# Four stage changes in a four-layer cross-attention kernel: router logits by column groups, a folded adapter loss, a later norm turn, and an early load of heads

### Which function is being tuned?

```python
# layers 0 and 3, router of 8 experts (top 1, top 2)
probs = softmax(x @ Wr)                       # x [2048, 256], Wr [256, 8]
# layer 1, adapter: one of 8 discriminators per sequence
inv_var = 1.0 / (sigma * sigma)               # [8, 256]
losses = (m2 @ inv_var.T - 2 * m1 @ (mu * inv_var).T + sum(mu * mu * inv_var, axis=1)) / D
idx = argmin(losses)                          # picks down_W, up_W, conv_W
# layer 2: attention of 16 heads on 64 context keys, then a low-rank MLP
# layer 3: causal-masked self-attention of 16 heads of width 32, then
x_out = x + o @ li1_w + li1_b
out = x_out + gelu(ln(x_out) @ li2_w + li2_b) @ li3_w + li3_b
```

### What does the change do?

Both routers hold the router weights four times side by side and make the logits of the four quarters of the tokens in four groups of 32 partitions of one bank; one copy takes the whole bank, and four full turns give logits in another order of tokens and experts, which VectorE reads through another view. The adapter's loss multiplies and sums the two mean terms on VectorE, and TensorE sums over partitions with a matrix of ones: two products for the constant term ahead of time and one for the rest. In the narrow stage the norm turns of steps 3 and 4 move behind the turns of the probabilities and the next queries, on TensorE and ScalarE. The heads of the first two pairs are loaded during self-attention, when the first sequence's heads are written, to a place of their own; pairs 2 to 5 are no longer held back by a buffer.

```diff
+QUARTERS = T // 512
+def route_products(core, wr, ready):
+    nc, ps = core["nc"], core["ps"]
+    for dc in range(DC):
+        for g in range(QUARTERS):
+            last = nc.tensor.matmul(ps[32 * g:32 * (g + 1), 0, :], wr[:, dc].rearrange("p n e -> p (n e)"),
+                                    core["xt"][:, dc, g * 512:(g + 1) * 512], start=(dc == 0), stop=(dc == DC - 1))
+    last.then_inc(ready, 1)
+def turn_logits(core, raw, ready):
+    for k in range(512 // P):
+        last = core["nc"].tensor.transpose(core["ps"][:, 4, k * P:(k + 1) * P], raw[:, k * P:(k + 1) * P],
+                                           core["ident"][:, :])
+    last.then_inc(ready, 1)
+def logits_of(core):
+    return core["ps"][:, 4, :].rearrange("p (k g x) -> p g k x", k=4, g=QUARTERS)[:, :, :, 0:E]
...
-        wr, gb, s1, s2 = carve([P, DC, E]), None, None, None
-        loads = [(wr[:, :, :], a[router].rearrange("(c p) e -> p c e", p=P))]
+        wr, gb, s1, s2 = carve([P, DC, QUARTERS, E]), None, None, None
+        loads = [(wr[:, :, n, :], a[router].rearrange("(c p) e -> p c e", p=P)) for n in range(QUARTERS)]
...
-                for g in range(T // 512):
-                    for dc in range(DC):
-                        last = nc.tensor.matmul(ps[0:E, g, :], wr[:, dc, :], core["xt"][:, dc, g * 512:(g + 1) * 512],
-                                                start=(dc == 0), stop=(dc == DC - 1))
-                    last.then_inc(raw_ready, 1)
-                for i in range(TILES):
-                    pe.wait_ge(raw_stored, i * P // 512 + 1)
-                    last = nc.tensor.transpose(ps[:, 4, i * E:(i + 1) * E], raw[:, i * P:(i + 1) * P],
-                                               core["ident"][0:E, 0:E])
-                last.then_inc(logits_ready, 1)
+                route_products(core, wr, raw_ready)
+                pe.wait_ge(raw_stored, 1)
+                turn_logits(core, raw, logits_ready)
...
-                for g in range(T // 512):
-                    act.wait_ge(raw_ready, g + 1)
-                    copy_bank(nc, raw[:, g * 512:(g + 1) * 512], ps[0:E, g, :]).then_inc(raw_stored, 1)
+                act.wait_ge(raw_ready, 1)
+                copy_bank(nc, raw[:, :], ps[:, 0, :]).then_inc(raw_stored, 1)
...
-                nc.gpsimd.memset(wide[:, 2], 1.0).then_inc(made, 1)
+                nc.gpsimd.memset(every_row[:, :], 1.0).then_inc(made, 1)
...
-                pe.wait_ge(means_wide, 1)
-                for b in range(B):
-                    for n in range(3 * DC):
-                        k, dc = n // DC, n % DC
-                        last = nc.tensor.matmul(ps[:, 3, b * E:(b + 1) * E], wide[:, k, dc, b, :], inv_t[:, k, dc, :],
-                                                start=(n == 0), stop=(n == 3 * DC - 1))
-                last.then_inc(losses_ready, 1)
+                pe.wait_ge(made, 1)
+                for dc in range(DC):
+                    nc.tensor.matmul(ps[:, 3, 0:B * E].rearrange("p (b e) -> p b e", b=B), every_row[:, :],
+                                     inv_t[:, 2, dc, :].unsqueeze(1).to_broadcast([P, B, E]), start=(dc == 0), stop=False)
+                pe.wait_ge(term_made, 1)
+                nc.tensor.matmul(ps[:, 3, 0:B * E], every_row[:, :], term[:, :, :].rearrange("p b e -> p (b e)"),
+                                 start=False, stop=True).then_inc(losses_ready, 1)
...
+                dve.wait_ge(prepared["inv_stored"], 1)
+                for k in range(2):
+                    for b in range(B):
+                        nc.vector.scalar_tensor_tensor(terms[:, k, :, b], sums[:, 1 - k, :, b].unsqueeze(2).to_broadcast([P, DC, E]),
+                                                       1.0 / TOK, inv_t[:, k], ALU.mult, ALU.mult)
+                dve.drain()
+                nc.vector.tensor_reduce(term[:, :, :], terms[:, :, :, :, :].rearrange("p k c b e -> p b e (k c)"),
+                                        AX_X, ALU.add).then_inc(term_made, 1)
                 dve.wait_ge(made, 6)
-                for k in range(2):
-                    last = ts(wide[:, k], sums[:, 1 - k].unsqueeze(3).to_broadcast([P, DC, B, P]), 1.0 / TOK, None, ALU.mult)
-                last.then_inc(means_wide, 1)
...
-                    if TURN <= j < PAIRS + TURN:
+                    if LATE <= j < PAIRS + TURN:       # LATE = 5, TURN = 3
                         pe.wait_ge(q_stored, min(j + 1, PAIRS))
                         pe.wait_ge(sums_read, min(j - 1, PAIRS))
                         norm_turn(pe, j - TURN, tiles_of(core["xn"]))
...
                         turn(j - 1, 1)
+                    if TURN <= j < LATE:
+                        pe.wait_ge(q_stored, j + 2)
+                        norm_turn(pe, j - TURN, tiles_of(core["xn"]))
...
+                    if e == GROUPS:
+                        for p in range(2):
+                            sp.wait_ge(out_sent[p], 16 * (GROUPS // 2))
+                        for j in range(EARLY):         # EARLY = 2
+                            load_heads(sp, heads, out_scratch, heads_in, j)
...
-                    for j in range(PAIRS):
-                        b, at = j // (PAIRS // B), (j % (PAIRS // B)) * PAIR
-                        if j == 0:
-                            for p in range(2):
-                                sp.wait_ge(heads_sent[p], 16 * (GROUPS // 2))
-                        if j >= 4:
+                    for j in range(EARLY, 4):
+                        load_heads(sp, heads, heads_scratch, heads_in, j)
+                    for p in range(2):
+                        sp.wait_ge(heads_sent[p], 16 * (ENTRIES // 2))
+                    fetch(sp, plan)
+                    for j in range(4, PAIRS):
+                        if j >= EARLY + 4:
                             sp.wait_ge(front_ready, j - 3)
-                        sp.dma_start(heads[:, j % 4], heads_scratch[b * GROUPS:(b + 1) * GROUPS, :, at:at + PAIR]
-                                     .rearrange("g p n -> p g n")).then_inc(heads_in[j], 16)
-                        if j == 1:
-                            for p in range(2):
-                                sp.wait_ge(heads_sent[p], 16 * (ENTRIES // 2))
-                            fetch(sp, plan)
+                        load_heads(sp, heads, heads_scratch, heads_in, j)
```

More of the change, by code:

```diff
@@ L764, in stage_top1 @@
         first_token, in_tile = sb("first_token", [P, TILES]), sb("in_tile", [P, 1])
-        raw = sb("raw", [E, T])
+        raw = sb("raw", [P, 512])
         pr, eq, hot = sb("pr", [P, TILES, E]), sb("eq", [P, TILES, E]), sb("hot", [P, TILES, E])
@@ L972, in _ @@
                 dve.wait_ge(logits_ready, 1)
-                logits = ps[:, 4, 0:TILES * E].rearrange("p (t e) -> p t e", e=E)
-                reduce(top[:, :], logits, AX_X, ALU.max)
+                logits = logits_of(core)
+                reduce(top[:, :].rearrange("p (g k) -> p g k", k=4), logits, AX_X, ALU.max)
                 dve.drain()
-                tt(pr[:, :, :], logits, over_experts(top[:, :]), ALU.subtract).then_inc(shifted, 1)
+                tt(pr[:, :, :].rearrange("p (g k) e -> p g k e", k=4), logits,
+                   top[:, :].rearrange("p (g k) -> p g k", k=4).unsqueeze(3).to_broadcast([P, QUARTERS, 4, E]),
+                   ALU.subtract).then_inc(shifted, 1)
                 dve.wait_ge(exped, 1)
@@ L1429, in _ @@
                 dve.wait_ge(logits_ready, 1)
-                logits = ps[:, 4, 0:TILES * E].rearrange("p (t e) -> p t e", e=E)
-                reduce(col[:, 0, :], logits, AX_X, ALU.max)
+                logits = logits_of(core)
+                reduce(col[:, 0, :].rearrange("p (g k) -> p g k", k=4), logits, AX_X, ALU.max)
                 dve.drain()
-                tt(pr[:, :, :], logits, over_experts(col[:, 0, :]), ALU.subtract).then_inc(shifted, 1)
+                tt(pr[:, :, :].rearrange("p (g k) e -> p g k e", k=4), logits,
+                   col[:, 0, :].rearrange("p (g k) -> p g k", k=4).unsqueeze(3).to_broadcast([P, QUARTERS, 4, E]),
+                   ALU.subtract).then_inc(shifted, 1)
                 dve.wait_ge(exped, 1)
@@ L1897, in stage_adapter @@
         made = sem("made")
-        means_wide, losses_ready, chosen, hot_turned = sem("means_wide"), sem("losses_ready"), sem("chosen"), sem("hot_turned")
+        term_made, losses_ready, chosen, hot_turned = sem("term_made"), sem("losses_ready"), sem("chosen"), sem("hot_turned")
         hot_stored, down_in = sem("hot_stored"), sem("down_in")
@@ L1908, in stage_adapter @@
         sums = sb("sums", [P, 2, DC, B])
-        wide = sb("wide", [P, 3, DC, B, P])
+        every_row, terms, term = sb("every_row", [P, P]), sb("terms", [P, 2, DC, B, E]), sb("term", [P, B, E])
         iota_e, iota_p = sb("iota_e", [P, E]), sb("iota_p", [P, 1])
@@ L2268, in stage_narrow_and_low_rank @@
     G, R = 4, 64
-    TURN, FIRST, HIDDEN, SECOND, LOW, ADD = 3, 3, 4, 4, 5, 6
```

(53 more changed lines are left out.)

### Where does the old version spend its time?

One profiled execution on the slowest core, in us unless ns is written; L12 is line 12 of the kernel. 1 busy time (PEld: TensorE's weight loads), 2 busy tenths in 40 slices (PEclk: granted clock), 3 DMA queues, 4 the chain that ended last, 5 costly groups with the idle time before them and its releaser, 6 DMA issues. The chain is left out here.

```text
span 2157.7 us, 34105 instructions
## 1 busy us (share of the span) xinstructions
PE 1944.7 (90%) x12515; PEld 1495.0 (69%) x12579; DVE 1183.3 (55%) x2344; ACT 927.2 (43%) x1890; POOL 545.2 (25%) x974
## 2 busy tenths in 40 slices
PE   6995996787989899999999799799898899999997
PEld 5663885576657566666666588555686788888897
DVE  4873222447866488888888444387333632323332
ACT  4221001324746688888888423233332422222232
POOL 2012322240225322222222233201132212122232
PEclk9997996598999999999999999899999999999999
DMA  3004552013006933344440300300000436564684
GB/s 102 1 1 145 167 155 54 24 25 34 1 1 184 269 82 77 88 99 99 99 99 11 116 20 10 65 1 1 16 1 32 156 127 188 155 200 149 192 289 157
DMA packets 169669, 198.94 MB, mean 92 GB/s; under 512 B 43627, under 2 KB 139907, under 8 KB 163361
## 3 DMA queue, kind: packets, MB, share of 16 engines
q1 hardware_dynamic: 157840, 183.67, 29.2%
q0 software_dynamic: 10944, 13.03, 3.2%
q10 hardware_dynamic: 720, 0.07, 0.0%
HBM read 162.45 MB, written 36.70 MB: 92 GB/s over the span
## 5 line engine op out<-in xcount | busy, mean ns | idle before, releaser
L3104 DVE TENSOR_REDUCE l3s_mx<-banks 128x1 f32<-128x1024 f32 x256 | 308.5, 1216 | 22.6 <-PE banks L2998 22.0
L1317 PE MATMUL banks<-l3f_xrt,l3f_w 128*128 128x256 f32 (+1 forms) x1536 | 275.5, 340 | 1.5 <-issue 1.5
L1317 PEld LDWEIGHTS banks<-l3f_xrt,l3f_w 128*128 128x128 f32 x1536 | 248.1, 191 | 26.9 <-issue 1.7
L2998 PE MATMUL banks<-l_stack 128*128 128x512 bf16 x960 | 249.0, 381 | 9.0 <-PEq L44 6.1
L1602 DVE TENSOR_SCALAR l3f_sg<-banks 128x256 f32<-128x256 f32 (+1 forms) x192 | 72.0, 375 | 280.3 <-PE banks L1317 280.3
L1384 ACT ACTIVATE l3f_sg<-l3f_sg 128x256 f32<-128x256 f32 (+1 forms) x192 | 72.3, 376 | 201.8 <-DVE l3f_sg L1602 201.8
L3095 ACT ACTIVATE x_features<-banks,l3s_mx 128x1024 f32<-128x1024 f32 x128 | 142.4, 1113 | 25.6 <-DVE l3s_mx L3104 24.2
L2998 PEld LDWEIGHTS banks<-l_stack 128*128 128x128 bf16 x1024 | 100.3, 98 | 73.7 <-issue 8.7
L3095 ACT ACTIVATE xn_tokens<-banks,l3s_mx 128x1024 f32<-128x1024 f32 x128 | 142.5, 1113 | 18.7 <-DVE l3s_mx L3104 18.6
L1330 PE MATMUL banks<-l3f_w,l3f_ht 128*128 128x256 f32 x624 | 138.5, 379 | 0.0
L3014 PE MATMUL banks<-ident,xn_tokens 128*128 128x128 f32 x832 | 120.7, 277 | 18.7 <-DVE l_shared L3067 9.9
(11 more groups left out here) (547 smaller groups left out, 3595.3 us busy)
## 6 DMA issues: line engine op xcount, KB each, us to landing
l3f_w<-in_L_ffn_gate_up_w_dram SPq DMA_DIRECT2D x24, 2048.0 KB, 8.3
l3f_w<-in_L_ffn_down_w_dram SPq DMA_DIRECT2D x24, 1024.0 KB, 7.4
l0f_w<-in_L_ffn_W_dram SPq DMA_DIRECT2D x16, 1024.0 KB, 7.1
l_stack<-l_q_part SPq DMA_DIRECT2D x64, 256.0 KB, 6.2
l_stack<-l_k_part SPq DMA_DIRECT2D x64, 256.0 KB, 11.8
l_q_part<-l_stack SPq DMA_DIRECT2D x24, 256.0 KB, 3.9
l_k_part<-l_stack SPq DMA_DIRECT2D x24, 256.0 KB, 4.2
l_values<-l_shared SPq DMA_DIRECT2D x16, 256.0 KB, 4.1
```

The costliest lines, as they stand in the source:

```text
L1317: last = nc.tensor.matmul(ps[:, f % 4, h * PAIR:h * PAIR + size(t)], w1_sb[:, p, dc, h * FF + f * P:h * FF + (f + 1) * P], xrt[:, p, dc, 0 ...
L2998: last = nc.tensor.matmul(ps[:, 2 * (v % SCORES) + h, :], stack[p][0][s][:, r, si * P:(si + 1) * P], stack[p][1][s][:, r, h * 512:(h + 1) ...
L3104: nc.vector.tensor_reduce(mx[:, v % RING:v % RING + 1], ps[:, 2 * (v % SCORES):2 * (v % SCORES) + 2, :].rearrange("p a n -> p (a n)"), AX_ ...
```

### How long did it take before?

| | before |
|---|---|
| time, median of 3 runs | 2156.38 us (2153.66 to 2159.11) |
| profiled execution, its own time | 2159.36 us |
| span of its records | 2157.7 us |
| PE (TensorE matmul) busy | 1944.7 us, 90% |
| DVE (VectorE) busy | 1183.3 us, 55% |
| ACT (ScalarE) busy | 927.2 us, 43% |
| POOL (GpSimd) busy | 545.2 us, 25% |
| mean granted TensorE clock | 0.947 |

### What happened to the run time?

The edit saved 1.0% of the run time.

| | before | after |
|---|---|---|
| time, median | 2155.66 us (2153.66 to 2159.11, 4 runs) | 2135.32 us (2134.8 to 2136.9, 4 runs) |
| ratio | | 0.9897, 95% interval 0.9885 to 0.9908 |
| span of the profiled execution | 2157.7 us | 2134.0 us |
| PE busy | 1944.7 us | 1930.5 us |
| mean granted TensorE clock | 0.947 | 0.951 |

The account below looks back on a forecast made before the run. The prediction took stretches where TensorE waits or runs chains of small steps as the bound. Routers 8 less 1.5, adapter 6, narrow stage 6 and heads 3.5 gave 22 us saved: 2135 us, range 2126 to 2147.

Parts of the forecast that it names:

- Routers, counted as 4 us in each stage less 1.5 us for the clock: Both router stages: shorter passes and turns save 4 us each; 1.5 us given back as the shared expert starts at lower clock.
- Adapter, 6 us: Adapter's loss: small VectorE products and one reduction replace 24 passes, bringing the loss copy from 422.09 to about 416: 6 us.
- Narrow stage, 6 us, the sum of TensorE's two waits: Narrow stage: turning the normalised pair later fills TensorE's waits of 3.01 and 3.21 us: 6 us.
- The later turn: Narrow stage: the later norm turn, also feeding the low-rank product, within the 6 us; named among terms most likely to shrink.
- Heads, 3.5 us: Self-attention to MLP: early load takes about 5 of TensorE's 7.43 us wait; weights land little sooner, so 3.5 us counted.
- The rival of a slower kernel by a lower clock: Whole kernel: mean granted clock falls from 0.947 to 0.935, busy time grows 25 us, about 2160 us; chance of slower 0.03.

### Why the sum was right and two of its terms were not

The time fell by 20.3 us, from 2155.66 to 2135.32 us, and the forecast was 2135 us. The main cause is that three chains on the path became shorter: the two routers (13.2 us come back by the medians when they alone are put back), the narrow stage's steps (5.7 us) and the adapter's loss (6.4 us). Putting back the early load of heads alone gives 2135.42 us, so that part pays nothing. That the forecast's sum came so near is in part luck: two of its terms missed, one too small and one too large, and the misses largely cancelled.

- **Routers, counted as 4 us in each stage less 1.5 us for the clock: too small.** The mechanism was right: four column groups run side by side, and 16 passes of 512 columns take 3.48 to 3.64 us, as was forecast from a run of 32-column passes elsewhere in the trace. The step that failed is the clock. It was taken to be at its lower level for the turns and the work behind them, and 4.5 us were rounded down to 4. In the top-2 stage the passes ran at the lower level (granted 0.50), but the four turns then took 0.66 us, not 1.1, and the first 32 passes of the shared expert took 7.07 us against 7.17 before. Over the turns 0.81 was granted, and 1.00 behind them: the clock rose while the chain still ran. So the chain fell from 9.71 to 4.95 us and from 10.32 to 5.11 us and nothing was given back. Through the two stages this pair of traces shows 6.0 and 6.4 us (other traces 4.5 to 6.1 and 3.8 to 6.3); in the first a part of the rest is the first expert's hidden step, 8.76 us against 10.01, with TensorE's clock up earlier. The Trainium skill, TensorEngine Tiling (Array Packing), section Performance Considerations, gives a factor of four for 32 columns. The trace agrees nearly: at the lower clock the weight loads of the passes of before stood 0.86 us apart, 13.8 us for 16, and now these take 3.64 us, a factor of 3.8. The gain in time is smaller, 9.20 to 3.64 us or a factor of 2.5, since in the kernel before the clock rose during the passes: the later weight loads stood 0.43 us apart.
- **Adapter, 6 us: right.** From the sums to the loss copy it is 1.86 us, was 7.88: the 5.26 us of passes are gone, and so is a wait of 1.49 us of VectorE for GpSimd ahead of them. Putting the old loss back costs 6.4 us. Of the 6.0 us up to the loss, this pair of traces lost 0.8 again in the steps up to the first hidden product, where TensorE's clock rose later. The new loss is not seen to cause it: with the same code there 0.69 to 0.77 was granted in that stretch, and with the old loss put back 0.69, where the kernel before had 0.80.
- **Narrow stage, 6 us, the sum of TensorE's two waits: near, if anything a little small.** The engine that sets the step is VectorE, busy for 11.18 of the 11.70 us of one step in the kernel after. TensorE's waits of 3.01 and 3.21 us reached it as waits of 4.09 and 2.94 us for the output product, 7.03 us together, and 7.0 us is what this pair of traces shows (5.9 to 7.3 us in the six kernels with the later turns). The later turn had been named as a term likely to shrink; nothing of it was seen to be lost behind the turn.
- **Heads, 3.5 us: wrong.** The forecast took 5 us off the wait for the first heads and saw that the MLP's weights would land little sooner, but charged only the difference of 1.5 us; it named this as a term that might shrink. The first head product did come 4.8 us earlier. TensorE then waited 4.26 us for the weights where it had waited 1.27 us for its tokens, and 0.50 of the clock was granted behind that wait, so that the next 32 passes took 9.81 us instead of 7.14. That gave back 4.8 us and more. A wait costs its length and the slower passes behind it, and the second was not counted. The Trainium skill, TensorE: Matmul & The Clock Gate, section "HAM oscillation — how this bites in real kernels", tells of waits for loads that throttle the clock for the burst behind them. The trace agrees, with 0.50 granted behind the wait of 4.26 us.
- **What the weights waited for.** Asking for them ahead of the heads of two pairs changed nothing (2134.63 us, wait 4.21 us). With all but the first matrix asked for during self-attention the wait fell to 1.27 us, the step to 7.15 us, and the kernel took 2129.9 us. The DMA engines were 96.5% busy between the last write of heads and the first hidden product, and 1717 of 4987 packets were under 512 bytes; shortly ahead of that product they moved only 37 to 115 GB/s for 2.8 us. The Trainium skill, DMA: Bandwidth & Descriptors, section "Why small descriptors are slow (HBM only)", says that each packet has a fixed overhead. The trace is in line with it: 4.48 MB took 96.5% of the engines' time over 16 us, and with the small packets moved ahead (96 of 2529 left) 3.67 MB took 66.2%, less for each MB. Whether the bytes or the small packets weigh more was not tried.
- **The rival of a slower kernel by a lower clock** did not come: the mean granted clock went from 0.947 to 0.951.

The four terms by this pair of traces are 12.4 us for the routers, 6.0 for the adapter, 7.0 for the narrow stage and -0.6 for the heads (against the kernel that loads them late), 24.8 in all, 4.5 more than the medians differ. The scatter between executions is of that size: up to the end of the first stage's scores, before any of the four parts acts, the profiled executions with these parts ran between 3.8 us later and 1.8 us earlier than the kernel before. The lead also grows by 2.6 us between the narrow stage and self-attention (15.3 to 17.9 us), where none of the parts acts; with the norm turns put back it grows there by 2.3 us and with the routers put back by 0.2 us, so this is scatter too.

### What carries over to other kernels?

When a wait is taken away, look for the load that would end it next, and charge not only that wait but also the lower clock behind it; a prefetch of a part of what a stage needs can be worth nothing. In a pipeline over several engines, size a removed wait at the engine whose own work sets the step, not at the engine that was seen waiting. A sum of several terms that comes out right says little on the terms: read the lead of one trace over the other at the start of each stage, and put single parts back.

### What did the runs show of the hardware?

Four 32-column groups of float32 passes with 512 columns, each group on its own data, ran 3.8 at a time: 16 passes in 3.64 us at the lower clock, where one group's stood 0.86 us apart. A wait of 4.26 us for a load was followed by passes at the lower clock, 32 of them in 9.81 us instead of 7.14. The same code runs with a different clock from execution to execution: in the stretch behind the adapter's loss the mean granted clock was 0.77 with the whole change and 0.69 with only the load of heads put back, which acts some 600 us later, and the first hidden product came 22.4 us behind the loss copy instead of 20.3.
